# Front loads of a latent cross-attention: query-key weights in two pieces, another load order, filler matmuls between the first matmul groups

## The edit

The `wkcq` and `wqr` of the first eight heads, 768 and 384 KB, are loaded as two pieces of four heads each, with a semaphore for each pair of pieces, and the products wait for their own piece. The order of the loads changes from

`wkcq`/`wqr` (first half), `wq` heads 0-3 (512 KB), `wq` heads 4-7 (512 KB), `wkr` (256 KB), `table` (416 KB), latents 0 (384 + 16 KB)

to

`wkcq`/`wqr` heads 0-3, `wkcq`/`wqr` heads 4-7, `table`, latents 0, `wq` heads 0-3, `wkr`, `wq` heads 4-7.

What follows these is in the same order as before. The filler matmuls ahead of the norm's transposes grow from 10 to 14, and three groups of 6, 6 and 8 are new. The two router loads share one semaphore.

```diff
-        self.s_aw, self.s_ctx_in = ([sem(f"{n}{i}") for i in range(2)] for n in ("aw", "ctx_in"))
+        self.s_aw, self.s_ctx_in = ([sem(f"{n}{i}") for i in range(k)] for n, k in (("aw", 3), ("ctx_in", 2)))
...
-        sp.dma_start(self.wkcq[:, 0], src["wkcq"][0]).then_inc(self.s_aw[0], 16)
-        sp.dma_start(self.wqr[:, 0], src["wqr"][0]).then_inc(self.s_aw[0], 16)
-        for n in range(2):
+        def queries(n):
             cols = slice(4 * n * DK, (4 * n + 4) * DK)
             sp.dma_start(self.wq[:, 0, :, cols], src["wq"][0][:, :, cols]).then_inc(self.s_wq[n], 16)
-        sp.dma_start(self.wkr[:, 0:4], src["wkr"][0]).then_inc(self.s_wkr[0], 16)
+        for n in range(2):
+            heads = slice(4 * n, 4 * n + 4)
+            sp.dma_start(self.wkcq[:, 0, :, heads, :], src["wkcq"][0][:, :, heads, :]).then_inc(self.s_aw[n], 16)
+            sp.dma_start(self.wqr[:, 0, :, heads, :], src["wqr"][0][:, :, heads, :]).then_inc(self.s_aw[n], 16)
         sp.dma_start(self.table[:], src["rope_table"]).then_inc(self.s_tab, 16)
         latents(0)
-        sp.dma_start(self.wkcq[:, 1], src["wkcq"][1]).then_inc(self.s_aw[1], 16)
-        sp.dma_start(self.wqr[:, 1], src["wqr"][1]).then_inc(self.s_aw[1], 16)
+        queries(0)
+        sp.dma_start(self.wkr[:, 0:4], src["wkr"][0]).then_inc(self.s_wkr[0], 16)
+        queries(1)
+        sp.dma_start(self.wkcq[:, 1], src["wkcq"][1]).then_inc(self.s_aw[2], 16)
+        sp.dma_start(self.wqr[:, 1], src["wqr"][1]).then_inc(self.s_aw[2], 16)
...
-        if j == 0:
-            pe.wait_ge(self.s_aw[hg], 32)
+        if j == 0 or (hg == 0 and j == 2):
+            pe.wait_ge(self.s_aw[2 * hg + j // 2], 32)
...
-        self.core.keep_warm(pe, self.bank_q[0], 10)
+        self.core.keep_warm(pe, self.bank_q[0], 14)
         pe.wait_ge(self.core.s_ident, 1)
         norm.tensor(pe, norm_banks)
-        for j in range(4):
+        self.core.keep_warm(pe, self.bank_q[0], 6)
+        for j in range(2):
             self.project_weights(pe, 0, j)
+        self.core.keep_warm(pe, self.bank_q[0], 6)
+        for j in range(2, 4):
+            self.project_weights(pe, 0, j)
+        self.core.keep_warm(pe, self.bank_q[0], 8)
         norm.wait_out(pe)
```

More of the change, by code:

```diff
@@ L1208, in route_tensor @@
         EW = self.router.shape[-1]
-        pe.wait_ge(self.s_router, 16)
+        pe.wait_ge(self.s_router, 32)
         self.norm.wait_out(pe)
@@ L1707, in perceiver @@
         f0_router, f1_router = place("f0_router", [P, HC, F0_E]), place("f1_router", [P, HC, F1_E + 2])
-        s_a0_w, s_f0_router, s_f1_router, s_x1_w, s_out = (
-            core.sem(n) for n in ("a0_w_in", "f0_router_in", "f1_router_in", "x1_w_in", "out"))
+        s_a0_w, s_routers, s_x1_w, s_out = (
+            core.sem(n) for n in ("a0_w_in", "routers_in", "x1_w_in", "out"))
         with ExitStack() as first, ExitStack() as kept:
@@ L1721, in perceiver @@
         mix = TimeMix(core, norms[4], place)
-        ffn0 = Experts(core, "f0", ring, 0, norms[2], place, F0_E, F0_K, F0_GROUPS, 0, False, f0_router, s_f0_router, norm_banks)
+        ffn0 = Experts(core, "f0", ring, 0, norms[2], place, F0_E, F0_K, F0_GROUPS, 0, False, f0_router, s_routers, norm_banks)
         ffn1 = Experts(core, "f1", ring, len(F0_GROUPS), norms[5], place, F1_E, F1_K, F1_GROUPS, len(F1_GROUPS) - 1, True,
-                       f1_router, s_f1_router, norm_banks)
+                       f1_router, s_routers, norm_banks)
         def group_views(name, groups):
@@ L1738, in _ @@
                     sp.dma_start(a0_w[n][:], src["a0_" + n]).then_inc(s_a0_w, 16)
-                sp.dma_start(f0_router[:], src["f0_router"]).then_inc(s_f0_router, 16)
-                sp.dma_start(f1_router[:], src["f1_router"]).then_inc(s_f1_router, 16)
+                sp.dma_start(f0_router[:], src["f0_router"]).then_inc(s_routers, 16)
+                sp.dma_start(f1_router[:], src["f1_router"]).then_inc(s_routers, 16)
                 latent.wait_first_done(sp)
```

## What the kernel has to compute

```python
q_hk = (hidden_q @ Wq.T).reshape(b, s, H, K)              # layer-normed tokens, 16 heads of 128
q_big = jnp.einsum('bshk,hkq->bshq', q_hk, w_kc_q)        # w_kc_q: 16 x 128 x 192
kv_rope = kv_c * cos[None] + _rotate_half(kv_c) * sin[None]
q_r = jnp.einsum('bshq,hqr->bhsr', q_big, W_qr)           # W_qr: 16 x 192 x 64
k_r = jnp.einsum('bld,hdr->bhlr', kv_rope, W_kr)
scores = jnp.einsum('bhsr,bhlr->bhsl', q_r, k_r)          # 1601 keys, then softmax, values, output
```

## Where the time went without the edit

| | before |
|---|---|
| median of 3 runs | 266.48 us (266.28 to 271.54) |
| span of the profiled execution, slowest core | 263.7 us (260.4 to 263.7 over the cores) |
| TensorE busy | 242.2 us, 92% of the span |
| VectorE, ScalarE, GpSimd busy | 158.1, 98.2, 131.5 us |
| chain that ended last | PE 72%, DVE 11%, issue 6%, DMA 5%, ACT 2% |

### Profiler output for the unedited kernel

How to read it: one execution, slowest core, us unless ns; L and a number is a source line. 1 busy time by engine, 2 the same in 40 slices (tenths; PEclk the granted TensorE clock), 3 DMA queues, 4 the chain that set the end, 5 groups by cost and what they waited for, 6 DMA issues and landing times.

```text
span 263.7 us, 5191 instructions; the slowest of 8 cores (260.4 to 263.7 us)
## 1 busy us (share of the span) xinstructions
PE 242.2 (92%) x1650; PEld 174.9 (66%) x1650; DVE 158.1 (60%) x322; ACT 98.2 (37%) x179; POOL 131.5 (50%) x126
## 2 busy tenths in 40 slices
PE   5399989999999999999988889999999889899985
PEld 1398885444545544446565789996557568899984
DVE  3016674552564564285357688884636968985773
ACT  2017356444434434441022346333312217435330
POOL 5615970656678678720248178960004405453540
PEclk9669999999999999999999999999999999999999
DMA  6999960003999800000350003669990000068000
GB/s 112 274 294 327 318 215 1 0 4 115 305 306 300 349 5 0 0 2 0 76 188 2 2 2 119 224 257 285 307 344 25 0 1 2 0 243 296 4 0 20
DMA packets 7029, 35.12 MB, mean 133 GB/s; under 512 B 1180, under 2 KB 1756, under 8 KB 4764
## 3 DMA queue, kind: packets, MB, share of 16 engines
q1 hardware_dynamic: 7004, 34.80, 41.5%
HBM read 34.66 MB, written 0.13 MB: 132 GB/s over the span
## 4 chain that ended last, share of the span: by engine, by line
PE 72%; DVE 11%; issue 6%; DMA 5%; ACT 2%; SPq 1%; POOL 1%; DVEq 0%; ACTq 0%; POOLq 0%
PE bank L1234 13%; PE bank L526 11%; PE bank L1260 7%; PE bank L477 7%; PE bank L493 6%; PE bank L499 5%; DMA la_wqr<-in_wqr 4%; PE bank L96 3%; PE bank L397 3%; PE bank L369 2%; DVE S L1369 2%; DMA x_wo<-in_x_wo 2%; PE bank L467 2%; PE bank L409 1%; DVE Hlo L1299 1%
## 5 line engine op out<-in xcount | busy, mean ns | idle before, releaser
L719 DVE TENSOR_REDUCE la_nm<-bank 128x1 f32<-128x400 f32 x64 | 35.4, 572 | 29.7 <-PE bank L477 29.0
L1286 POOL TENSOR_TENSOR down_low<-ring,down_high 128x1024 fp32r<-128x1024 f32 (+1 forms) x14 | 33.3, 2382 | 32.8 <-ACT down_high L1278 32.8
L1234 PE MATMUL bank<-xT,ring 128*128 128x128 f32 (+1 forms) x408 | 48.5, 276 | 1.2 <-DVE S L1369 1.2
L1234 PEld LDWEIGHTS bank<-xT,ring 128*128 128x128 f32 (+1 forms) x408 | 46.8, 191 | 1.8 <-issue 1.5
L684 ACT ACTIVATE la_PT<-bank 128x512 f32<-128x512 f32 x48 | 28.5, 596 | 32.1 <-PE bank L499 31.8
L764 POOL TENSOR_TENSOR la_PS<-la_PS,la_PT 128x1024 f32<-128x1024 f32 x12 | 28.5, 2373 | 13.7 <-ACT la_PT L684 13.7
L526 PE MATMUL bank<-la_PT,la_KV 128*64 128x256 f32 x192 | 31.1, 404 | 0.0
L477 PE MATMUL bank<-la_KThi,la_Q 128*128 128x400 f32 x64 | 23.9, 414 | 0.6 <-ACT la_KThi L669 0.4
L1299 DVE TENSOR_TENSOR Hlo<-H,Hhi 128x512 fp32r<-128x512 f32 (+1 forms) x14 | 22.6, 1616 | 1.5 <-ACT Hhi L1294 1.4
L186 POOL TENSOR_TENSOR ln_root<-ln_var,minus_half 128x1 f32<-128x1 f32 x7 | 3.9, 559 | 38.2 <-DVE ln_var L166 25.1
L96 PE MATMUL bank<-idle 128*128 128x512 bf16 x82 | 21.0, 399 | 1.9 <-DVE idle L698 1.9
(11 more groups left out here) (246 smaller groups left out, 428.5 us busy)
## 6 DMA issues: line engine op xcount, KB each, us to landing
ring<-in_f_stream SPq DMA_DIRECT2D x13, 1536.0 KB, 12.6
la_wo<-in_woT SPq DMA_DIRECT2D x1, 2048.0 KB, 23.9
la_wkcq<-in_wkcq SPq DMA_DIRECT2D x2, 768.0 KB, 10.2
ring<-in_f_stream SPq DMA_DIRECT2D x1, 1152.0 KB, 7.5
la_wq<-in_wq SPq DMA_DIRECT2D x2, 512.0 KB, 10.4
la_wq<-in_wq SPq DMA_DIRECT2D x1, 1024.0 KB, 16.9
la_wqr<-in_wqr SPq DMA_DIRECT2D x2, 384.0 KB, 12.1
la_raw<-in_ctx SPq DMA_DIRECT2D x2, 384.0 KB
```

What stands on the lines that cost most here:

```text
L719: dve.tensor_reduce(self.nm[:, k, c:c + 1], self.psS[i % 2][:, 0:min(b, KEYS) - a], AX.X, ALU.max).then_inc(self.s_mx, 1)
L1234: last = pe.matmul(bank[g % 2][0:rows, i * P:(i + 1) * P], self.weight(g, i, k, c, rows), xT[:, c, :], start=(c == 0), stop=(c == HC - 1))
L1286: pool.tensor_tensor(self.ring.low[n % 3][:, 0:tiles, :], self.ring.down(n)[:, 0:tiles, :], self.ring.high[n % 3][:, 0:tiles, :].bitcast(F ...
```

## Forecast, written ahead of the run

TensorE's chain was taken to bound the front: query group one from 15.9 to 17.7 us, key weights to 18.6, group two to 20.4, against 21.4 before. About 1.0 us stays to the end: 265.5 us, range 264.2 to 266.9.

## On the chip

The edit cost 1.3% of the run time.

The changed kernel takes 269.5 us (median of 4 runs, 268.81 to 270.71), against 266.38 us for the kernel before in the same comparison: a ratio of 1.0129, interval 1.0091 to 1.0167. It is slower by some 3 us; 265.5 was forecast. In a second comparison the ratio was 1.0075 (1.0048 to 1.0103). All ratios here are of fast executions alone (one is left out when a die runs longer at a lower granted clock, or when it is over 1.5% above the fastest of its kernel), so they need not be the quotient of the medians.

A forecast was written before the change was run, and what follows sets the result against it.

The forecast's parts named there:

- the lower clock costs 3.0 us and the fillers give most of it back: TensorE in the front: lower clock costs 1.3 us on weight products, 1.7 on first query group; fillers recover most.
- the query weights of heads 0 to 3 land at 15.9 us: Front loads: these weights end at 2,608 KB in the queue, estimated at 15.9 us, when query group one starts.
- those of heads 4 to 7 land at 18.5 us: Front loads: these query weights end at 3,376 KB, 18.5 us, where the latents landed before, at 295 KB per us.
- smaller pieces cost nothing in the forecast itself: Front loads: smaller pieces of the split loads slow transfers only in the slow case of 267.8 us.
- the way to the other side: Front: smaller pieces and busier start slow transfers, second group's weights land after 20.5 us, lower clock returns; 267.8 us.
- the second query group ends at 20.4 us, against 21.4 before: TensorE's new front chain: after key weights to 18.6 us, query group two takes 1.79 us; about 1.0 us gained.
- earlier latents are worth nothing by themselves: Front: earlier latents free VectorE and GpSimd, but keys' transposes follow latent queries in program order; no gain by itself.
- TensorE hands the difference on to the end: Behind the front: TensorE is nearly always busy and passes the gained microsecond on to the kernel's end.

## Looking back

### Why the prediction was wrong

The main cause of the loss: the front of this kernel ends when the last load that it needs has landed, plus about 4 us of work behind that load, and the new order puts a load last that lands later than the last one did before. In the kernel before, the last one is the latents, rotated from 17.55 us on in the median core. In the changed kernel it is the query weights of heads 4 to 7, whose matmuls start at 19.83 us. The transposes of the keys, with which attention begins, start at 23.8 us instead of 21.5, and that difference is still there (2.4 us) when the last stage begins its routing.

The split costs the front too, in another way: with it every load behind the split ones is issued 1.8 us later (4.2 us instead of 2.4, on every core), and in the old order the latents are late with it. So each move is enough by itself to make the transposes late. With the new order alone, whole loads and the old fillers, the transposes started at 24.0 us; with the split alone, in the old order, at 24.1 us, and that kernel's time was 0.64% above the one before (interval 0.20 to 1.07; its profile is of one of its longer executions, 271.5 us where the median is 268.7). And neither is the only cause: with the old order put back into the changed kernel the transposes started at 23.1 us and the ratio was 1.0221 (1.0103 to 1.0338), with whole loads put back at 24.4 us and 1.0201 (1.0068 to 1.0334).

The costs don't add up. With the new fillers in all four kernels, the transposes start at 22.2 us with neither move, at 23.1 with the split, at 24.4 with the new order and at 23.8 with both; in the new order the split doesn't make the last load later (19.83 us, and 20.48 with whole loads). By these landmarks the order costs more than the split, but they come from one profile each, and the same changed kernel in another profile had 23.2 us. How the 3 us of time divide between the two was not separated.

Point by point:

- That the lower clock costs 3.0 us and the fillers give most of it back: the clock came back. The granted clock between 13.0 and 15.2 us is 1.00 on every core instead of 0.50 to 0.76, the first query group takes 2.02 us instead of 2.98 in the median core (3.49 on the slowest). The Trainium skill (TensorE: Matmul & The Clock Gate, Part 1) says that the throttled state is the default and that activity releases it. The trace agrees: on core 0 of the kernel before, TensorE ran without a gap from 12 us on, at a granted clock of 0.50 until 16 us and at 1.00 from 18 us. But the clock was not the limit of the front. With the fillers alone the transposes started at 22.2 us, no earlier than before: on five cores the rotation of the latents then ended last, on the others TensorE, with fillers in front of matmuls that could have started.
- That the query weights of heads 0 to 3 land at 15.9 us: their matmuls start at 15.8 in the median core.
- That those of heads 4 to 7 land at 18.5 us, where as many bytes stood ahead of the last load before: this step failed. On the six cores that waited for them they landed at 19.3 to 20.9 us, 19.8 in the median. The forecast divided the bytes queued up to a load by one rate, 295 KB per us, and the place in the queue doesn't fix the landing: with 3,376 KB up to and with it, the latents were there at 17.55 us in the median core before, these query weights at 20.5 us with the loads whole in the new order. That is later than with the split, so the split isn't what made them late in this order. In the kernel before, the median core had moved some 3,700 KB by 16 us, more than stood ahead of the latents, so part of what was moved belonged to loads queued behind them; why these weights land 2 to 3 us after the latents did is not known.
- That smaller pieces cost nothing in the forecast itself: it left this term out and named it only as the way to the other side. By 8 us the median core of the changed kernel had moved about 914 KB instead of 1,256. The pieces have rows of 1 and 2 KB instead of 4 and 8. The Trainium skill (DMA: Bandwidth & Descriptors, Why small descriptors are slow (HBM only)) gives a fixed cost of about 3 cycles per packet beside one per 32 bytes, by which 1 KB rows would lose some 9% and 2 KB rows less (an estimate from that page); with the split alone 23% fewer bytes were moved by 8 us, so the measurement decides. The later issue of the loads is there in every kernel with the split, and the deficit hardly grows after 8 us (290 KB then, 305 KB at 16 us), which speaks for a late start rather than a slower rate; no run separates the issue from the size of the rows.
- That the second query group ends at 20.4 us, against 21.4 before: this failed most. 21.4 was read from one trace row of the slowest core, which is the core with the latest front of the eight. In the median core that group began at 17.05 us and, at 1.95 us, ended at 19.0; in the changed kernel it ended at 21.8. Against 19.0 the forecast 20.4 is itself a loss of 1.4 us, and the late landing added another 1.4. Compared latest core with latest core it is the same difference: 24.2 us after, 21.4 before. So a loss of 2.8 us stands where a gain of 1.0 was forecast.
- That earlier latents are worth nothing by themselves: true on three of the eight cores, the slowest among them. In five cores (in one of them only just) the transposes of the keys waited for the end of the rotation, so there it was the latents that ended the front, and a faster TensorE had nothing to win.
- That TensorE hands the difference on to the end: mostly. 2.2 us at the transposes became 2.4 at the last routing and 2.95 in the median span. Half a microsecond of it is added behind the output transfer, in every kernel with the split (see below).
- The way to the other side that was named, smaller pieces slowing the loads, weights after 20.5 us, TensorE back at the lower clock, is in part what core 6 of the changed kernel shows: 3.58 us of waiting, but for the weights of heads 0 to 3, then 3.25 us for the first query group, the second at 22.28 us without a wait. On the other seven cores the first group ran at the full clock (2.02 us). Its price of 267.8 us was too low.

The core that set the profiled span lost a further 1.5 us far from the front. Core 1 of the changed kernel has 2.98 us between the start of the cross-attention values and that of 16 transposes that wait for GpSimd, and runs these at the lower clock. The timeline of core 1 of the changed kernel:

```profile
142.38 3.55 PE L993 MATMUL bank<-ident,a_E 128*128 128x128 f32 x16 [1.89 <-POOL a_E L1074]
```

and of core 1 of the kernel before:

```profile
138.97 2.02 PE L983 MATMUL bank<-ident,a_E 128*128 128x128 f32 x16 [1.80 <-POOL a_E L1064]
```

The kernel before waits nearly as long, 1.80 us, and keeps its clock. Such a fall near 140 us was seen on one of eight cores of the changed kernel, on one when it ran again, on four with whole loads put back, on one each with the split alone and the new order alone, and on none before, with the fillers alone or with the old order put back. Whether the change brings it on was not settled; without it core 6 would have set the span at 266.9 us.

### What to carry to other kernels

Before a change of load order is priced, look on every core for the wait that ends the stage: on the slowest core of a profile another wait can end last than on most. Where a stage is fed by one stream of loads, moving a load forward makes another the last one; what counts is when the last needed load lands and how much work hangs behind it. Splitting a load so that work starts earlier can hold up every load issued behind it, so price it at the last load and not at the first, with the time that its extra issues take; and a clock that is won back counts only where matmuls, not data, end the stage.

### What the runs showed of the hardware that was not expected

- Issuing a load in smaller rows took SyncE longer, for half the bytes: 0.69 and 0.59 us for the halves of the two query-key loads, against 0.36 and 0.41 us for the whole ones.
- In the first 4 us one core of each pair (0 and 1, 2 and 3, 4 and 5, 6 and 7) takes more of the loads: in the kernel before 476 to 524 KB on cores 1, 2, 4 and 6, and 294 to 328 on the others. With the split alone the leaders, cores 1, 3, 5 and 6, moved 322 to 380 KB against 156 to 224, and were the ones whose latents landed last, at 21.3 to 22.6 us. In the profile of the changed kernel only the last pair shows it (332 against 156 KB).
- From the issue of the output transfer to the end of the span it is 2.0 us in the kernels with whole loads and 2.5 us in all with the split (on core 0: 260.39 to 262.4 before, 262.26 to 264.8 changed, 263.63 to 265.6 with whole loads put back, 258.65 to 261.2 with the split alone), although the transfer itself took 1.7 us before and after the change. The split adds two load instructions to SyncE near the start; why the end is longer is not known.
- With the old order put back into the changed kernel, TensorE of core 4 was idle for 3.38 us up to 26.0 us; from 30 to 34 and from 34 to 38 us it was busy for 4.00 of 4.00 us, at a granted clock of 0.50 and 0.53. That a wait could be followed by so long a stretch at half the clock was not expected.
